# The reciprocal softmax sums of layer 0, spread over the partitions by DMA through DRAM in place of TensorE

### What does this kernel compute?

```python
def _L0_conv_ref(x, q_weight, k_weight, v_weight, gamma):
    xf = x.reshape(b, c, n)                         # b 4, c 256, n 4096
    q = jnp.einsum('dc,bcn->bdn', q_weight, xf)     # d 32
    k = jnp.einsum('dc,bcn->bdn', k_weight, xf)
    v = jnp.einsum('oc,bcn->bon', v_weight, xf)
    energy = jnp.einsum('bdi,bdj->bij', q, k)
    attn = jax.nn.softmax(energy, axis=-1)
    out = jnp.einsum('bcj,bij->bci', v, attn)
    return gamma[0] * out.reshape(b, c, w, h) + x

def _L1_conv_ref(x, wf, bf, wg, bg, wh, bh, wv, bv, gamma):
    f, g, h = ...                                   # 32 x n each, with biases
    attn = jax.nn.softmax(jnp.einsum('bcq,bck->bqk', f, g), axis=-1)
    x0 = jnp.einsum('bck,bqk->bcq', h, attn)
    v = jnp.einsum('bcn,oc->bon', x0, wv) + bv[:, None]
    return v.reshape(B, C, W, H) * gamma[0] + x

x = _L0_conv_ref(x, ...)
x = _L1_conv_ref(x, ...)
```

### Which lines change?

The reciprocals go into the first 4 of 72 zeroed columns of `turned`. One transpose puts them into 72 rows of `aux`, of which ScalarE copies 4 rows of 128, times gamma, to `l_turned0`. A DMA on SyncE's queue writes these to a row of 512 in DRAM, and, once that has landed, a second one reads the row to all 128 partitions of `r_all`. `take_sums` waits for the second. The wait for the former unit's use of `r_all` moves from ScalarE to SyncE.

```diff
+        turned = sb("turned", [P, 2, 2, TURN])          # TURN = 72
+        l_turned0 = sb("l_turned0", [SUB, 2, P])
-        linv = sb("linv", [P, 2, SUB])
+        r_rows = nc.dram_tensor("r_rows", [2, QB], F32).ap()
...
+            def spread_factor(unit):                     # on SyncE
+                kind, idx = kind_of(unit)
+                eng.wait_ge(r_taken[kind], idx + 1)
+                if idx:
+                    eng.wait_ge(r_ok[kind], 16 * idx)
+                eng.dma_start(r_rows[kind].rearrange("(s p) -> s p", p=P), l_turned0[:, kind, :]).then_inc(r_saved[kind], 16)
+                eng.wait_ge(r_saved[kind], 16 * (idx + 1))
+                if idx and kind:
+                    eng.wait_ge(gsum_ok, 2 * idx)
+                elif idx:
+                    eng.wait_ge(y_ok, CT * idx)
+                eng.dma_start(r_all[:, kind, :], r_rows[kind:kind + 1].to_broadcast([P, QB])).then_inc(r_ok[kind], 16)
...
             def turn_factor(unit):                       # on TensorE
                 kind, idx = kind_of(unit)
-                take_aux(r_ok[kind], idx + 1)
+                take_aux(r_taken[kind], idx + 1)
                 eng.wait_ge(l_step[kind], 3 * (idx + 1))
-                for s in range(SUB):
-                    mm = eng.transpose(aux[:, 0, s * P:(s + 1) * P],
-                                       linv[:, kind, s:s + 1].to_broadcast([P, P]), ident[:, :])
-                mm.then_inc(r_psum[kind], 1)
+                eng.transpose(aux[0:TURN, 0, 0:P], turned[:, kind, 1, :], ident[:, :]).then_inc(r_psum[kind], 1)
...
             def put_factor(unit):                        # on ScalarE
                 eng.wait_ge(r_psum[kind], idx + 1)
                 if idx:
-                    if kind:
-                        eng.wait_ge(gsum_ok, 2 * idx)
-                    else:
-                        eng.wait_ge(y_ok, CT * idx)
-                eng.activation(r_all[:, kind, :], aux[:, 0, :], ACT.Copy, scale=gam[:, 0:1]).then_inc(r_ok[kind], 1)
+                    eng.wait_ge(r_saved[kind], 16 * idx)
+                eng.activation(l_turned0[:, kind, :], aux[0:SUB, 0, 0:P], ACT.Copy, scale=gam[0:SUB, 0:1]).then_inc(r_taken[kind], 1)
...
-                eng.reciprocal(linv[:, kind, :], lsum[:, kind, :]).then_inc(l_step[kind], 1)
+                eng.reciprocal(turned[:, kind, 1, 0:SUB], lsum[:, kind, :]).then_inc(l_step[kind], 1)
...
             def take_sums(unit):                         # on VectorE
-                eng.wait_ge(r_ok[kind], idx + 1)
+                eng.wait_ge(r_ok[kind], 16 * (idx + 1))
...
+            eng.memset(turned[:, :, :, :], 0.0).then_inc(zeroed, 1)
```

More of the change, by code:

```diff
@@ L41 @@
 KROWS = STACK + 2
+TURN = 72
 XROWS = 3 * D
@@ L458, in build @@
         r_psum, r_ok = [sem("r_psum0"), sem("r_psum1")], [sem("r_ok0"), sem("r_ok1")]
+        r_taken, r_saved = [sem("r_taken0"), sem("r_taken1")], [sem("r_saved0"), sem("r_saved1")]
         st_psum, exp_ok, pv_done = sem("st_psum"), sem("exp_ok"), sem("pv_done")
@@ L475, in build @@
         W_LOADS = 5
-        ZEROED = 4
+        ZEROED = 5
         XT_PIECE = KT // 16
@@ L535, in _ @@
             load_xt(3)
+            for t in range(NT):
+                for stage, unit in todo("tensor", t):
+                    if stage == "turn_factor":
+                        spread_factor(unit)
             for i in range(NOWN - 1):
```

### What did one profiled run look like?

How to read it: one execution, slowest core, us unless ns; L and a number is a source line. 1 busy time by engine, 2 the same in 40 slices (tenths; PEclk the granted TensorE clock), 3 DMA queues, 4 the chain that set the end, 5 groups by cost and what they waited for, 6 DMA issues and landing times.

```text
span 595.4 us, 7864 instructions; the slowest of 8 cores (592.0 to 595.4 us)
## 1 busy us (share of the span) xinstructions
PE 574.8 (97%) x2544; PEld 393.1 (66%) x2544; DVE 465.2 (78%) x776; ACT 453.2 (76%) x984; POOL 417.5 (70%) x342
## 2 busy tenths in 40 slices
PE   8999999999999999998999999999998999999997
PEld 3667677777777777776777777777865634444443
DVE  2888987889599879858789776877968877888654
ACT  2887899998899999889999987965557635545662
POOL 4585998975578676666986666878687643857763
PEclk9999999999999999999999999999999979999999
DMA  8930000000000000000000000000000000000001
GB/s 220 305 107 1 0 1 1 1 0 2 0 1 1 1 1 2 0 1 1 1 1 2 0 1 1 1 0 2 1 0 1 0 1 1 2 19 18 36 19 53
DMA packets 5352, 11.96 MB, mean 20 GB/s; under 512 B 864, under 2 KB 1728, under 8 KB 4800
## 3 DMA queue, kind: packets, MB, share of 16 engines
q1 hardware_dynamic: 5312, 11.47, 6.3%
HBM read 9.37 MB, written 2.10 MB: 19 GB/s over the span
## 4 chain that ended last, share of the span: by engine, by line
PE 74%; DVE 12%; ACT 7%; issue 4%; POOL 2%; DMA 1%; SPq 0%; DVEq 0%; POOLq 0%; ACTq 0%
PE mx L704 10%; PE acc_own L756 8%; PE st L736 8%; PE acc_own L757 7%; PE acc_own L758 7%; PE rest L856 7%; DVE negmax L1211 6%; PE rest L774 4%; PE rest L775 4%; PE st L831 2%; ACT mx L1031 2%; PE acc_own L831 2%; ACT e_t L1066 2%; PE rest L783 2%; DMA x_oth<-in_x 1%
## 5 line engine op out<-in xcount | busy, mean ns | idle before, releaser
L627 POOL TENSOR_TENSOR p_lo<-e_t,p_hi 128x512 fp32r<-128x512 f32 x215 | 281.9, 1329 | 105.3 <-DVE p_hi L1246 61.0
L1211 DVE TENSOR_REDUCE negmax<-mx 128x1 f32<-128x512 f32 (+1 forms) x308 | 210.8, 699 | 72.1 <-PE mx L704 67.9
L1066 ACT ACTIVATE e_t<-st 128x512 f32<-128x512 f32 x256 | 155.0, 607 | 30.1 <-PE st L736 29.4
L1031 ACT ACTIVATE mx<-mx,negmax 128x512 f32<-128x512 f32 (+1 forms) x191 | 131.8, 691 | 27.5 <-DVE negmax L1211 26.3
L704 PE MATMUL mx<-k_stack,q_stack 96*128 96x512 f32 x300 | 122.7, 425 | 6.1 <-ACT mx L1031 2.8
L1246 DVE TENSOR_REDUCE p_hi<-e_t 128x512 fp32r<-128x512 f32 x161 | 108.3, 677 | 4.3 <-ACT e_t L1066 3.8
L636 POOL TENSOR_TENSOR s<-e 128x512 f32<-128x512 f32 x59 | 77.0, 1333 | 44.6 <-PE rest L862 43.6
L756 PE MATMUL acc_own<-p_hi,xt_hi 128*128 128x512 f32 x256 | 106.5, 416 | 1.0 <-DVE y L1269 0.7
L736 PE MATMUL st<-q_stack,k_stack 98*128 98x512 f32 x256 | 102.8, 404 | 2.4 <-ACT e_t L1066 1.8
L758 PE MATMUL acc_own<-p_lo,xt_hi 128*128 128x512 f32 x256 | 101.2, 395 | 0.0
L757 PE MATMUL acc_own<-p_hi,xt_lo 128*128 128x512 f32 x256 | 101.2, 395 | 0.0
(11 more groups left out here) (162 smaller groups left out, 714.1 us busy)
## 6 DMA issues: line engine op xcount, KB each, us to landing
xt_raw<-in_xt SPq DMA_DIRECT2D x4, 1024.0 KB, 16.5
x_own<-in_x SPq DMA_DIRECT2D x4, 512.0 KB, 10.1
x_oth<-in_x SPq DMA_DIRECT2D x4, 512.0 KB, 11.7
out<-y SPq DMA_DIRECT2D x6, 256.0 KB, 2.5
out<-y SPq DMA_DIRECT2D x4, 128.0 KB, 2.0
w_vn_sb<-in_w_vn SPq DMA_DIRECT2D x1, 256.0 KB, 7.3
w_v_sb<-in_w_v SPq DMA_DIRECT2D x1, 256.0 KB, 15.1
w_all_sb<-in_w_all SPq DMA_DIRECT2D x1, 224.0 KB, 3.2
```

Source lines behind the costliest of these rows:

```text
L627: eng.tensor_tensor(p_lo[:, t % RING, :], e_t[:, t % RING, :], p_hi[:, t % RING, :].bitcast(F32), ALU.subtract).then_inc(lo_ok["pool"], 1)
L1031: eng.activation(row_bank(k), row_bank(k), ACT.Exp, bias=negmax[:, kind, s, c:c + 1], accum_out=lpart[:, kind, s, c:c + 1]).then_inc(rowsu ...
L1066: eng.activation(e_t[:, t % RING, :], st[:, t % 2, :], ACT.Exp).then_inc(exp_ok, 1)
L1211: eng.tensor_reduce(negmax[:, maxima_of(unit), s, c:c + 1], row_bank(k), AX.X if unit != NOWN else AX.XY, ALU.max, negate=True)\
```

### How fast was the old version?

| | before |
|---|---|
| median of 3 runs | 596.48 us (596.13 to 599.63) |
| profiled execution, its own time | 597.48 us |
| span of its slowest core (core 2) | 595.4 us |
| spans of all cores | 592.0 to 595.4 us |
| busy TensorE / VectorE / ScalarE / GpSimd | 97% / 78% / 76% / 70% |
| chain that ended last, TensorE's share | 74% |
| copy of the factors to `r_all` (L1060) | x8, median 680 ns |
| landing of the loads, median | 3.2 us (224 KB) to 16.5 us (1,024 KB) |
| landing of the stores, median | 2.0 us (128 KB) and 2.5 us (256 KB) |

### What did the forecast say?

The prediction took TensorE to bound the kernel where the change acts: 596.5 - 2.2 (transposes) - 0.2 (fewer waits through ScalarE's shorter copy) = 594.1 us. The range was 592.0 to 596.6 us, to hold it 8 times in 10.

### Faster or slower?

About level: a run takes 0.49% less time than it did.

| | before | after |
|---|---|---|
| median, same chip, 17 executions each | 597.48 us | 595.48 us |
| fastest execution | 596.13 us | 593.94 us |
| ratio of the two, with its 95% interval | | 0.9951 (0.9932 to 0.9970) |
| profiled execution, its own time | 597.48 us | 594.58 us |
| spans of its cores | 592.0 to 595.4 us | 590.5 to 592.5 us |

The change makes the kernel a little faster: 0.49% is 2.9 us of 596.5 us, with 1.8 to 4.1 us by the interval. Taken off the 596.5 us of the forecast, that gives 593.6 us, which is inside the range and 0.5 us beyond the predicted 594.1 us. The medians in the table differ by 2.0 us and the fastest executions by 2.2 us. Executions in which the four cores of one die ran over 1% longer at a lower granted clock are left out of the ratio.

The account below looks back on a forecast made before the run.

Parts of the forecast that it names:

- TensorE bounds the kernel here, so its time is what counts: From 200 to 300 us TensorE is busy 97.8 of 100 us, ScalarE 91.3; others count only if TensorE waits.
- Three transposes at 0.09 us each are 0.27 us a unit, eight times: TensorE's turn in each of 8 units: removing three of four transposes saves 0.27 us, 2.2 us in all.
- ScalarE's shorter copy is worth 0.2 us: Copy shrinking from 128 x 512 to 4 x 128 frees at most 5.4 us of ScalarE; 0.2 us counted as fewer TensorE waits.
- The transfers have ample room and cost nothing: Two transfers per unit land in some 5 us, cost no compute engine anything; tightest is the last unit, 29 us.
- Slower, if both transfers took 16.5 us: Strongest way to slower: last unit's factors land at 472.8 us, 4.1 us after their reader was due, giving 598.2 us.

### Why was the prediction right, and in which steps it was not?

The ratio of 0.9951 (0.9932 to 0.9970) is a gain of 2.9 us, with 1.8 to 4.1 us by its interval, and 2.4 us was forecast. Only 1.6 to 1.7 us of it are shown to come from the change, and the main cause is TensorE's time in five of the eight units, where the three transposes that are gone free 0.33 us in each. The rest goes along with the granted clock.

- *TensorE bounds the kernel here, so its time is what counts.* Right in the main. With the three transposes put back in every unit and all else of the change kept, the time from the opening's transposes to the last reader of the factors rose from 419.72 to 421.29 us, against 421.45 us in the kernel before. So 1.57 of the 1.73 us that this stretch gained are TensorE's. The cores that ran at the full clock say the same: 590.9 us with the change, 592.6 us with the transposes put back, 592.6 us before.
- *Three transposes at 0.09 us each are 0.27 us a unit, eight times.* Two errors, of opposite sign. The four took 0.36 us from start to start, but that is not four equal parts: one alone delays the next matmul by only 0.03 us, so a unit saves 0.33 us, or 2.6 us in all. And not all eight count. This step failed: the prediction took every TensorE microsecond as one of the path, though the trace before showed a wait of 0.34 us for VectorE's `y`, the product that frees the accumulator, a few matmuls behind the transposes of unit 4. VectorE began `y` 1.04 us behind the score matmul that stands ahead of the transposes, with four of them and with one. So in units 4, 5 and 6, three of the other half's four, the transposes only fill that wait, which grew from 0.34 to 0.67 us in unit 4. Put back in these three, they cost nothing (419.71 us); put back in the other five, 1.60 us, near 5 x 0.33 = 1.65 us.
- *ScalarE's shorter copy is worth 0.2 us.* It shrank from 0.68 to 0.34 us. With the old copy and its old wait beside the single transpose, the stretch was 0.50 us longer; the short copy and both transfers beside the four transposes gained only 0.16 us. So it is worth 0.2 to 0.5 us; the lower figure has the cost of the transfers in it, and no run has the one without the other beside four transposes.
- *The transfers have ample room and cost nothing.* Right as to the room; that they cost nothing is not shown to better than 0.3 us. The 2 KB store and the 256 KB read took 1.2 and 3.9 us, some 5.1 us together where 5 was estimated, and 29 us were there for the last unit. If the short copy is worth its 0.50 us beside four transposes too, the transfers and the moved wait cost 0.50 - 0.16, some 0.3 us, all eight together; that is an estimate from two runs. The Trainium skill, DMA: Bandwidth & Descriptors, section "Anatomy of one DMA", has a fixed cost of about 2.0 us for a transfer issued by GpSimd. These transfers go by SyncE's queue, another path, and the trace shows 1.2 us from the store's issue to the next issue, which waited for its landing.
- *Slower, if both transfers took 16.5 us.* That did not happen: the slowest second transfer of all cores took 5.1 us.
- *The rest of the total.* The stretch accounts for 1.73 us. In the profiled executions its start came 0.3 us earlier (47.35 to 47.04 us). That isn't the change's: the kernel before with nothing changed but the place of the other half's transposes, which has neither the new memset nor the transfers, starts the stretch at 46.98 us. The part behind the stretch was 0.4 us shorter (124.96 to 124.56 us), and that is the granted clock: on the cores without a dip it is 124.2 to 124.3 us before and 124.1 to 124.3 us after. In the execution before, the clock stood at 0.66 or 0.83 on four cores from 480 to 490 us; after, three cores had a dip. Over all executions 19% of the cores before and 8% after had a mean clock of 0.995 or less. With the three transposes put back in every unit it was 7%, though the cores at full clock were no faster than before, so the saved transposes are hardly the reason. No run shows what is. So of the 2.4 us forecast 1.7 were there, and that the total came out close is luck in the clock.

The Trainium skill, TensorE: Matmul & The Clock Gate, Part 4 on transposes, gives about 275 ns for one inside a kernel, in a passage on 128x128 bf16. The trace agrees for the duration, 0.27 us, here in float32. What TensorE is kept from is another number: 0.36 us for four and 0.03 us for one, from start to start.

### What carries over to other kernels?

Price work on a pipelined engine from the start of the group to the start of what follows, and don't divide a group's price by its count: four transposes took 0.36 us and one 0.03 us. Then ask for each place, also on the engine that bounds the kernel, what its next wait is: work ahead of a wait for another engine, whose own work doesn't depend on it, is free up to the length of that wait, and taking it out only makes the wait longer. Where the time of the slowest core also holds dips of the clock, compare a stretch ahead of them, or the cores at full clock: here they gave 1.7 and 1.6 us where the timed ratio gave 2.9 us. A broadcast over the partitions that nobody needs for tens of microseconds can go through DRAM: here it took 4.2 to 5.6 us by the medians of the cores, and an estimate from two runs puts the cost of all eight at 0.3 us.

### What was not expected of the hardware?

- A transpose that follows a 512-column matmul delays the next matmul by 0.03 us, while each further one adds about 0.11 us (three more, 0.33 us). The matmul behind a turn needs 0.31 to 0.32 us to its follower and not 0.23, with one transpose or four.
- ScalarE's copy of 4 x 128 elements took 0.34 us, still half of the 0.68 us for 128 x 512.
- A store of 2 KB to DRAM had landed 1.2 us after its issue (438.91 to 440.09 us), quicker than the 2.0 us of the kernel's own stores of 128 KB.
- The clock dips in layer 1 are short and decide which core is the slowest: in all 42 executions of the kernel before it was one with a mean granted clock of 0.998 or less. On core 2 in the trace before, a granted clock of 0.66 from 480 to 490 us made the part behind the stretch 126.6 us where the undisturbed cores took 124.2 to 124.3 us.
